# Squares moved to ScalarE, a cast wait moved, and FFN loads queued ahead of output stores

## What was changed

In the first block the sum of squares of a tile is made by ScalarE (Square with accumulation, ahead of the wait for the tile's variance) and no longer by VectorE; VectorE waits for it before it makes the variance. Each engine has a scratch tile of its own. GpSimd no longer waits for the casts at the end of the first block: the Wo casts count on a semaphore of their own, which SyncE waits for before it loads Wo, and the FFN casts are waited for before the first FFN weight is loaded. In the third block SyncE issues the x1c load of a chunk and the weights of its first four groups before the output stores of the chunk before, and the other twelve groups behind those stores.

```diff
--- before.py
+++ after.py
@@ -112,6 +112,7 @@
         s_x1s = [Sem(gctx, nc, f"a_sx1s{i}") for i in range(2)]
         s_q3 = Sem(gctx, nc, "a_sq3")
         s_wc = Sem(gctx, nc, "q_swc")
+        s_wcw = Sem(gctx, nc, "q_swcw")
         s_wol = Sem(gctx, nc, "a_swol")
         s_acc = [Sem(gctx, nc, f"f_sacc{i}") for i in range(2)]
         s_v3 = Sem(gctx, nc, "a_sv3")
@@ -158,6 +159,7 @@
             h1T = E(nc.sbuf_tensor("h1T", [128, CT, QTS * 128], BF16))
             wbuf = [E(nc.sbuf_tensor(f"wbuf{i}", [128, CT, 128], BF16)) for i in range(2)]
             vscr = E(nc.sbuf_tensor("vscr", [128, C], BF16))
+            vscr2 = E(nc.sbuf_tensor("vscr2", [128, C], BF16))
             qev = [E(nc.sbuf_tensor(f"qev{i}", [128, 512], BF16)) for i in range(4)]
             bq_s = E(nc.sbuf_tensor("bq_s", [128, 8], F32))
             bk_s = E(nc.sbuf_tensor("bk_s", [128, 8], F32))
@@ -202,13 +204,12 @@
                             swl[fg % 2].inc(d, 16)
                     for dt in range(8):
                         d = g.dma_start(out=wo_bf[dt], in_=wo_h[dt])
-                        s_wc.inc(d, 16)
+                        s_wcw.inc(d, 16)
                     for gi in range(G):
                         d = g.dma_start(out=up_bf[gi], in_=up_h[gi])
                         s_wc.inc(d, 16)
                         d = g.dma_start(out=dn_bf[gi], in_=dn_h[gi])
                         s_wc.inc(d, 16)
-                    g.wait_ge(s_wc.h, s_wc.n)
 
                 @blk.sync
                 def _(sy):
@@ -237,6 +238,10 @@
                     for ch in range(NQ):
                         for i in range(QTS):
                             t = ch * QTS + i
+                            s.wait_ge(sx[t % 3].h, 16 * (t // 3 + 1))
+                            a = s.activation(vscr[:], xb[t % 3][:], AF.Square,
+                                             accum_out=s2q[:, t:t + 1])
+                            ssq.inc(a)
                             s.wait_ge(sv2.h, t + 1)
                             a = s.activation(lnvq[:, t:t + 1], varq[:, t:t + 1], AF.Ln)
                             qch_s.rt(s, a)
@@ -270,21 +275,17 @@
                 def _(v):
                     for t in range(T):
                         v.wait_ge(sx[t % 3].h, 16 * (t // 3 + 1))
-                        a = v.tensor_scalar(out=vscr[:], in0=xb[t % 3][:],
+                        a = v.tensor_scalar(out=vscr2[:], in0=xb[t % 3][:],
                                             scalar1=1.0, scalar2=None,
                                             op0=ALU.mult, op1=ALU.add,
                                             accum_out=s1q[:, t:t + 1])
-                        qch_v.rt(v, a)
-                        a = v.scalar_tensor_tensor(out=vscr[:], in0=xb[t % 3][:],
-                                                   scalar=1.0, in1=xb[t % 3][:],
-                                                   op0=ALU.mult, op1=ALU.mult,
-                                                   accum_out=s2q[:, t:t + 1])
                         qch_v.rt(v, a)
                         a = v.tensor_scalar(out=meanq[:, t:t + 1], in0=s1q[:, t:t + 1],
                                             scalar1=1.0 / C, scalar2=None, op0=ALU.mult)
                         qch_v.rt(v, a)
                         v.tensor_mul(msqq[:, t:t + 1], meanq[:, t:t + 1],
                                      meanq[:, t:t + 1])
+                        v.wait_ge(ssq.h, t + 1)
                         a = v.tensor_scalar(out=varq[:, t:t + 1], in0=s2q[:, t:t + 1],
                                             scalar1=1.0 / C, scalar2=EPS,
                                             op0=ALU.mult, op1=ALU.add)
@@ -386,6 +387,7 @@
                     for dt in range(8):
                         d = sy.dma_start(out=kT[:, dt, :], in_=k_hh[dt])
                         skt.inc(d, 16)
+                    sy.wait_ge(s_wcw.h, 128)
                     for dt in range(8):
                         d = sy.dma_start(out=wo_sb[:, dt, :], in_=wo_bf[dt])
                         s_wol.inc(d, 16)
@@ -699,31 +701,50 @@
             with nc.Block() as blk:
                 @blk.sync
                 def _(sy):
-                    for c in range(NF):
+                    for c in range(NF + 1):
+                        if c < NF:
+                            if c >= 1:
+                                sy.wait_ge(sh2.h, FTS * c)
+                                sy.wait_ge(sxl.h, 16 * c)
+                            src = x1_hh[c * FTS:(c + 1) * FTS].rearrange(
+                                "a p m -> p a m")
+                            d = sy.dma_start(out=x1c[:], in_=src)
+                            sxl.inc(d, 16)
+                            for gi in range(4):
+                                gg = c * G + gi
+                                if gg == 0 and c == 0:
+                                    sy.wait_ge(s_wc.h, 512)
+                                if gg >= 4:
+                                    sy.wait_ge(sdnt.h, FTS * (gg - 3))
+                                    sy.wait_ge(swf[gg % 4].h, 32 * (gg // 4))
+                                d = sy.dma_start(out=up_sb[gi % 4][:],
+                                                 in_=up_bf[gi])
+                                swf[gg % 4].inc(d, 16)
+                                d = sy.dma_start(out=dn_sb[gi % 4][:],
+                                                 in_=dn_bf[gi])
+                                swf[gg % 4].inc(d, 16)
                         if c >= 1:
-                            sy.wait_ge(sh2.h, FTS * c)
-                            sy.wait_ge(sxl.h, 16 * c)
-                        src = x1_hh[c * FTS:(c + 1) * FTS].rearrange(
-                            "a p m -> p a m")
-                        d = sy.dma_start(out=x1c[:], in_=src)
-                        sxl.inc(d, 16)
-                        for gi in range(G):
-                            gg = c * G + gi
-                            if gg >= 4:
+                            cp = c - 1
+                            for tl in range(FTS):
+                                tg = cp * FTS + tl
+                                sy.wait_ge(s_acc[tg % 2].h, 32 * (tg // 2 + 1))
+                                if tg >= 2:
+                                    sy.wait_ge(sost[tg % 2].h, 16 * (tg // 2))
+                                d = sy.dma_start(
+                                    out=out_h[tg * 128:(tg + 1) * 128, :],
+                                    in_=outb[tl % 2][:])
+                                sost[tg % 2].inc(d, 16)
+                        if c < NF:
+                            for gi in range(4, G):
+                                gg = c * G + gi
                                 sy.wait_ge(sdnt.h, FTS * (gg - 3))
                                 sy.wait_ge(swf[gg % 4].h, 32 * (gg // 4))
-                            d = sy.dma_start(out=up_sb[gi % 4][:], in_=up_bf[gi])
-                            swf[gg % 4].inc(d, 16)
-                            d = sy.dma_start(out=dn_sb[gi % 4][:], in_=dn_bf[gi])
-                            swf[gg % 4].inc(d, 16)
-                        for tl in range(FTS):
-                            tg = c * FTS + tl
-                            sy.wait_ge(s_acc[tg % 2].h, 32 * (tg // 2 + 1))
-                            if tg >= 2:
-                                sy.wait_ge(sost[tg % 2].h, 16 * (tg // 2))
-                            d = sy.dma_start(out=out_h[tg * 128:(tg + 1) * 128, :],
-                                             in_=outb[tl % 2][:])
-                            sost[tg % 2].inc(d, 16)
+                                d = sy.dma_start(out=up_sb[gi % 4][:],
+                                                 in_=up_bf[gi])
+                                swf[gg % 4].inc(d, 16)
+                                d = sy.dma_start(out=dn_sb[gi % 4][:],
+                                                 in_=dn_bf[gi])
+                                swf[gg % 4].inc(d, 16)
                     for ss in sost:
                         sy.wait_ge(ss.h, ss.n)
 
```

## The computation

```python
# x: (8, 2048, 4096) float32
x = x + layernorm(attention(layernorm(x)))
x = x + layernorm(ffn(layernorm(x)))

# attention: one head, d = 1024
qkv = x @ Wqkv + bqkv                      # 4096 -> 3 x 1024
attn = softmax(q @ k.T / 32)
out  = (attn @ v) @ Wo + bo                # 1024 -> 4096

# ffn: features permuted, then 16 independent groups of 256, and back
t = x[:, perm].reshape(tokens, 16, 256)
t = gelu(einsum('bhd,hdm->bhm', t, up))    # 256 -> 1024
t = einsum('bhm,hmd->bhd', t, down)        # 1024 -> 256
```

## Where the time went without the edit

| what | value |
|---|---|
| median of 2 runs | 2984.28 us (2983.97 to 2984.59) |
| the profiled execution's own time | 2985.34 us |
| its span, slowest core (cores: 2957.4 to 2983.8) | 2983.8 us |
| PE busy | 1729.0 us (58%) |
| VectorE busy | 648.5 us (22%) |
| ScalarE busy | 815.5 us (27%) |
| DMA queue of GpSimd (software) | 135.32 MB, 25.5% |
| DMA queue of SyncE (hardware) | 151.01 MB, 14.8% |
| granted TensorE clock, mean of this core | 0.81 |

### One profiled run, no edit

How to read it: one execution, slowest core, us unless ns; L and a number is a source line. 1 busy time by engine, 2 the same in 40 slices (tenths; PEclk the granted TensorE clock), 3 DMA queues, 4 the chain that set the end, 5 groups by cost and what they waited for, 6 DMA issues and landing times. The chain is left out here.

```text
span 2983.8 us, 25593 instructions; the slowest of 8 cores (2957.4 to 2983.8 us)
## 1 busy us (share of the span) xinstructions
PE 1729.0 (58%) x9600; PEld 903.4 (30%) x9600; DVE 648.5 (22%) x1428; ACT 815.5 (27%) x674; POOL 88.5 (3%) x153
## 2 busy tenths in 40 slices
PE   1111799999999200076676676655923941860880
PEld 1111344444444100033232233223612621540550
DVE  4666200000000000024434334332211111120220
ACT  1221111101110000012333323334553553551653
POOL 0000000000002000000000000000000000000000
PEclk8555899999999655588898898877966975985995
DMA  4234132332335998912212212104346338319326
GB/s 76 51 57 71 25 62 47 62 62 52 59 62 76 117 112 104 241 23 64 63 33 64 60 36 64 49 22 156 141 127 212 141 87 279 114 57 297 124 87 225
DMA packets 89288, 287.97 MB, mean 97 GB/s; under 512 B 40128, under 2 KB 52416, under 8 KB 69840
## 3 DMA queue, kind: packets, MB, share of 16 engines
q0 software_dynamic: 16656, 135.32, 25.5%
q1 hardware_dynamic: 72512, 151.01, 14.8%
HBM read 287.35 MB, written 88.08 MB: 126 GB/s over the span
## 5 line engine op out<-in xcount | busy, mean ns | idle before, releaser
L340 PE MATMUL ps_q<-h1T,wbuf 128*128 128x512 bf16 x3072 | 663.6, 380 | 0.0
L340 PEld LDWEIGHTS ps_q<-h1T,wbuf 128*128 128x128 bf16 x3072 | 300.4, 98 | 362.8 <-issue 0.6
L474 PE MATMUL ps_p<-wo_sb,oT 128*128 128x512 bf16 x1024 | 252.6, 413 | 172.5 <-DVE oT L522 172.5
L766 ACT ACTIVATE midT<-ps_m 128x1024 bf16<-128x1024 f32 x256 | 248.1, 1021 | 219.2 <-PE ps_m L883 219.2
L457 PE MATMUL ps_s<-kT,qt 128*128 128x512 bf16 x512 | 115.2, 384 | 285.3 <-DMA qt<-q_scr 285.3
L883 PE MATMUL ps_m<-h2T,up_sb 128*128 128x512 bf16 x1024 | 245.2, 378 | 38.9 <-ACT midT L766 34.4
L865 PE MATMUL ps_t<-identG,h 128*128 128x128 bf16 x512 | 42.6, 241 | 360.0 <-ACT h L756 347.0
L526 DVE TENSOR_REDUCE negmax<-ps_s 128x1 f32<-128x2048 f32 x16 | 36.5, 2282 | 963.4 <-PE ps_s L457 963.4
L900 PE MATMUL ps_f<-dn_sb,midT 128*128 128x256 bf16 x2048 | 233.4, 273 | 0.0
L324 PE MATMUL ps_t<-identG,h 128*128 128x128 bf16 x512 | 58.6, 305 | 267.0 <-ACT h L249 265.6
L900 PEld LDWEIGHTS ps_f<-dn_sb,midT 128*128 128x128 bf16 x2048 | 200.1, 98 | 36.2
(11 more groups left out here) (90 smaller groups left out, 1176.4 us busy)
## 6 DMA issues: line engine op xcount, KB each, us to landing
up_sb<-up_bf SPq DMA_DIRECT2D x64, 512.0 KB, 4.3
dn_sb<-dn_bf SPq DMA_DIRECT2D x64, 512.0 KB, 5.2
outb<-x_scr POOLq DMA_DIRECT2D x32, 1024.0 KB, 10.1
out<-outb SPq DMA_DIRECT2D x16, 2048.0 KB, 10.0
xb<-x POOLq DMA_DIRECT2D x16, 1024.0 KB, 10.0
xr<-x POOLq DMA_DIRECT2D x16, 1024.0 KB, 9.4
x_scr<-x1b POOLq DMA_DIRECT2D x16, 1024.0 KB, 5.1
x1c<-x_scr SPq DMA_DIRECT2D x4, 4096.0 KB, 20.9
```

The lines of the kernel that those rows point to most:

```text
L340: last = tn.matmul(ps_q[grp % 4][:], wbuf[fg % 2][:, ct, :], h1T[:, ct, s_i * 512:(s_i + 1) * 512], start=(ct == 0), stop=(ct == CT - 1))
L474: last = tn.matmul(ps_p[pg % 3][:], oT[(t - 1) % 2][:, dt, :], wo_sb[:, dt, cq * 512:(cq + 1) * 512], start=(dt == 0), stop=(dt == 7))
L766: a = s.activation(midT[gi % 2][:, 2 * q:2 * q + 2, :], ps_m[q % 2][:], AF.Gelu)
```

## Timing with the edit

| kernel | median us | runs |
|---|---|---|
| before | 2982.59 (2979.5 to 2984.64) | 10 |
| after | 2785.72 (lowest 2783.0) | 11 |

The account below looks back on a forecast made before the run. Three stages, each bound by something else: VectorE's chain in the first normalisation, x1c loads queued behind FFN output stores, DMA work before attention. Gains of 73 + 123 + 5 = 201 us give 2783 us, range 2755 to 2812.

Parts of the forecast that it names:

- The first normalisation, forecast 73 us: First block: VectorE carries a tile's chain; moving the squares to ScalarE saves about 4.5 us, 16 times: 73 us.
- The chunk boundaries, forecast 123 us: FFN: with x1c loaded during the chunk before, h follows outb at once; 41 us at three boundaries, 123 us.
- The barrier, forecast 5 us (0 to 25): Before attention: preloads start earlier but share the DMA engines with casts; 5 us counted, by estimate 0 to 25.
- the barrier no longer waits for the casts: End of the first block, before attention: frees at most the 39 us in which nothing but DMA runs.
- conserved work: Before attention: DMA, busy 0.70 then 0.93, has the same work to do, so only 5 us of 39 counted.
- The way to the other side, TensorE's clock: Dense stages: shorter pauses could cost full clock; half the gain and 90 us more lost, about 2975 us; given little chance.

## Looking back

### Why the prediction was right, and where its reason was not

The forecast was 2783 us as 73 + 123 + 5 = 201 us of gain; measured were 2785.7 us, a ratio of 0.9336 or 198 us of gain.

**Main cause.** Two pieces of waiting were taken off the path, and they make up the gain. Each was put into the kernel before by itself: the squares moved to ScalarE gave 2909.0 us (ratio 0.9753), and the FFN's loads queued ahead of its output stores gave 2860.0 us (ratio 0.9591). Against the 2982.7 us of the kernel before beside them that is 73.8 and 122.7 us, together 196.5 of the 198 us.

**The first normalisation, forecast 73 us: right.** VectorE carried the chain of a tile, so its 4.4 us pass of squares, 4.5 us with the read of its accumulator, counted in full, 16 times. The period fell from 19.39 to 14.84 us and the first q matmul came 72.2 us earlier. ScalarE could take the work at no cost because it stood idle 15 us of every tile: its Square of the next tile (3.6 us) runs while TensorE transposes this one.

**The chunk boundaries, forecast 123 us: right in size, and too simple in its cause.** The forecast was that ScalarE would no longer stand idle for 41 us at each of three boundaries, waiting for x1c, the next chunk's input. Three chunk periods shrank from 720.9 to 597.8 us, 123 us. The forecast put all of it down to the x1c load behind the stores. With x1c loaded early and the weights of the first four groups left behind the stores, the periods took 637.9 us: TensorE then waited for weights, 40.3 us in all at the three boundaries. So the x1c load alone is worth 83 us, and the other 40 us need the weights early too. The forecast removed one wait of a chain and reckoned tacitly that nothing else stood close behind it; it came out because the change moved both loads, which for the forecast was luck.

**The barrier, forecast 5 us (0 to 25): right in size, wrong in its reason.** The forecast let the preloads of attention start up to 39 us earlier, beside the last casts, and counted 5 us because the DMA work stays the same. The step that failed is "the barrier no longer waits for the casts". It still does. The barrier that closes a block drains every engine, and GpSimd's drain lasts until its queued DMAs have landed: with the explicit wait taken out alone, that drain grew from 6.9 to 230.2 us, and kT, the first preload, was issued 4.7 us earlier instead of 39. Those 4.7 us are the drain's own time, as far as the trace shows: it took 6.9 us even behind the wait for the casts, and now ends 2.3 us after the moment at which that wait had ended. That they are as many as the forecast 5 us is luck. The preloads never shared the engines with the casts in the changed kernel, so the forecast's argument of conserved work had nothing to act on.

**The conserved work itself was sound.** With the drain taken out of the first block's barrier as well, the preloads started 31 us earlier, beside the casts, and attention began at most some 5 us earlier. The kernel took 2791.4 us, no less than the changed one, as GpSimd's next drain, at the end of attention, then took 9.6 instead of 2.7 us. What bounds the stretch between the last q/k/v matmul and attention is the DMA work queued there. With the 32 FFN casts moved out of it, into attention, attention began 155 us earlier and the kernel took 2626.2 us in one run, 345 us less than the kernel before on the same chip.

**The way to the other side, TensorE's clock,** did not happen. The cores of the changed kernel were granted 0.824 to 0.838 in the mean, against 0.81 in the kernel before. The dense stretches kept the full clock: in the changed kernel without the drain it was 1.00 over 600 us of q/k/v matmuls and in the matmuls of all four chunks, as in the kernel before. The higher mean fits the shorter pauses: 198 us less at about 0.5 gives, by an estimate from 0.81 over 2983.8 us, 0.83.

### What to carry to other kernels

To free a barrier from a DMA it isn't enough to take out the wait that names it: look at what the closing barrier itself does on the queue that issued the transfers, and how long the drain there takes. Then ask whether the stretch is short of an earlier start or of DMA time; where the DMA engines are busy all the way, as they were here at 0.95 to 1.02, work moved elsewhere shortens it (155 us here) and an earlier start hardly does (0 to 5 us). And in a queue that issues in program order, put all loads that the next stage needs first ahead of the stores, not only the one that the chain names: left behind the stores, the next one cost 13 us of the 41 at each boundary.

### What the runs showed of the hardware

- GpSimd's drain at a barrier waits for its own outstanding DMAs: 230 us with 40 casts queued, 87 us with 8. It also takes time when they have long landed: 6.9 us at the end of the first block behind a wait for the casts. With no drain there, the next one took 9.6 instead of 2.7 us, and with 32 casts moved into attention 5.4 us. So leaving a drain out put its own time off to the next one. SyncE's drain took 7 ns at the end of the first block; SyncE waits for its stores by semaphore just before, so whether its drain would wait too isn't shown.
- Queued casts from DRAM to DRAM hold up small stores badly: a 128 KB store of v took 87 us from issue to landing in the kernel before, while DMA was busy 1.02 and moved 114 GB/s; the preloads of attention moved 231 GB/s at 0.93. The profile counts a cast by its bfloat16 result (512 KB for an FFN weight that is 1 MB in float32), so the casts read about twice the 114 GB/s, by estimate 228 GB/s, near the rate of the preloads.
- The Trainium skill, page "ScalarE: Activation LUTs", section "What ACT_TABLE_LOAD costs", gives an instruction with immediate scale and bias 186 ns and 0.833 ns an element, and about 93 ns more for each scale or bias read from a tile. By that, an estimate for 4096 elements is 3.60 us, and 3.78 us with both read from tiles. The traces agree: 3.60 to 3.62 us for Square, and 3.78 to 3.80 us for Identity with scale and bias from tiles.
